# Differential attention for eight sequences: twelve interleaved steps per sequence, and queries and keys as high and low bf16 parts

## The diff under test

The four score banks now serve scores only. Two further banks (job_ps) take all other TensorE products, and the turning and value buffers shrink from two banks to one each. All other work is cut into pieces, each placed in one of the twelve score steps of a sequence: the projections of sequence b+1 and the closing work of b-1 run among the scores of b. The order is written out for sequences -1 to B+1, where pieces that do not exist are left out; a loop covers 2 to 5, two at a time. Queries and keys are biased into float32 buffers; GpSimd writes their bf16 high part (adding zero) and their low part, and a score is three bf16 matmuls in place of one float32 matmul. Queries, keys and values are double-buffered, and the factors of the mix are found once for a quad instead of once for a pair.

```diff
-        tr_ps, pv_ps = bank("tr_ps", 2), bank("pv_ps", 2)
+        tr_ps, pv_ps, job_ps = bank("tr_ps"), bank("pv_ps"), [bank(f"job_ps{i}") for i in range(2)]
...
+        q_raw, keys_raw = sb("q_raw", [P, KT, L]), sb("keys_raw", [P, KT, 2, L])
+        zero = sb("zero", [P, 1])
+        q, keys, v = split_ring("q", [P, KT, L]), split_ring("keys", [P, KT, 2, L]), ring(2, "v", [P, NT, VW])
...
-        def over_sequences(eng, early, heads, late):
-
-
-
-            for f in early:
-                f(0)
-            heads(0, none, lambda f: f(1))
-            with eng.Fori(1, B - 1) as b:
-                heads(b, lambda f: f(b - 1), lambda f: f(b + 1))
-            heads(B - 1, lambda f: f(B - 2), none)
-            for f in late:
-                f(B - 1)
+        by_tile = lambda ps: ps[:].rearrange("p (t c) -> p t c", c=L)
+        by_head = lambda t, half: t[:].rearrange("p i (g h d) -> p g i h d", g=2, d=VD)[:, half]
+        over_d = lambda t: t.rearrange("p i (h o) -> p i h o", o=1).to_broadcast([P, NT, 8, VD])
+        exists = lambda b: not isinstance(b, int) or 0 <= b < B
+
+        def wait_for(eng, sem, count):
+
+            if not (isinstance(count, int) and count <= 0):
+                eng.wait_ge(sem, count)
+
+        def over_sequences(eng, sequence):
+
+            sequence(-1, 1)
+            sequence(0, 0)
+            sequence(1, 1)
+            with eng.Fori(1, B // 2 - 1) as i:
+                for par in range(2):
+                    sequence(2 * i + par, par)
+            sequence(B - 2, 0)
+            sequence(B - 1, 1)
+            sequence(B, 0)
+            sequence(B + 1, 1)
...
+            def free(b, bank, s):
+
+                for back in range(3):
+                    for at, ahead, freed in reversed(FREED[bank]):
+                        if (back or at < s) and exists(b - back + (1 if ahead else -1)):
+                            pe.wait_ge(*freed(b - back))
+                            return
+
...
+            def project(b, s, w, n, bank):
+                if exists(b + 1):
+                    free(b, bank, s)
+                    pe.wait_ge(xt_lo, 2 * (b + 2))
                     for u in range(2):
                         m = 2 * n + u
                         for t in range(KT):
-                            last = split_matmul(pe, ps[:, u * L:(u + 1) * L], [y[:, t, m * P:(m + 1) * P] for y in w],
+                            last = split_matmul(pe, job_ps[bank][:, u * L:(u + 1) * L], [y[:, t, m * P:(m + 1) * P] for y in w],
                                                 [y[:, t, :] for y in xt], u + t == 0, t == KT - 1, check=False)
                     last.then_inc(projected, 1)
...
+                        pe.wait_ge(q_split, 2 * (b + 1))
+                        pe.wait_ge(keys_split, 2 * (b + 1))
+                    wait_for(pe, exp_done, UNITS * b + u0 - SLOTS + 2)
                     i = 0 if n == 0 else 1
                     width = 2 * (i + 1) * P
                     for g, h in enumerate((0, 1) if n == 0 else (n - 1,)):
-                        for _, p, _, ps, _ in pair:
-                            m, row = divmod(heads_of(p)[h], ROWS)
-                            rs = slice(row * VD, (row + 1) * VD)
-                            pe.matmul(ps[:, g * width:(g + 1) * width], q[rs, m, i * P:(i + 1) * P],
-                                      keys[rs, m, :, 0:(i + 1) * P], start=(g == 0), stop=False, skip_group_check=True)
+                        for w, (x, y) in enumerate(PARTS):
+                            for _, p, ps, _ in pair:
+                                m, row = divmod(heads_of(p)[h], ROWS)
+                                rs = slice(row * VD, (row + 1) * VD)
+                                pe.matmul(ps[:, g * width:(g + 1) * width], q[par][x][rs, m, i * P:(i + 1) * P],
+                                          keys[par][y][rs, m, :, 0:(i + 1) * P], start=(g + w == 0), stop=False, skip_group_check=True)
...
+            def sequence(b, par):
+                jobs = ((lambda: turn_x(b, 0),), (lambda: turn_x(b, 1),), (lambda: turn_back(b, 0),),
+                        (lambda: project(b, 3, k.w_q, 0, 1),),
+                        (lambda: turn_back(b, 1), lambda: project(b, 4, k.w_q, 1, 1)),
+                        (lambda: project(b, 5, k.w_k, 0, 0),), (lambda: turn_attention(b, 0),), (lambda: turn_attention(b, 1),),
+                        (lambda: project(b, 8, k.w_k, 1, 1),), (lambda: project_values(b),),
+                        (lambda: project_out(b, 0),), (lambda: project_out(b, 1),))
+                for quad in range(QUADS):
+                    c, _, cq = quad_ago(b, par, quad, 1)
+                    for n in range(3):
+                        score(b, par, quad, n)
+                        if n == 0:
+                            values(*quad_ago(b, par, quad, 2))
+                        else:
+                            turn(c, 2 * cq + n - 1, 0)
+                        for job in jobs[3 * quad + n]:
+                            job()
+                        if n:
+                            turn(c, 2 * cq + n - 1, 1)
+            over_sequences(pe, sequence)
...
+            def weigh(b, par, quad):
+
+                if exists(b):
+                    dve.wait_ge(exp_done, UNITS * b + 6 * (quad + 1))
+                    step = Steps(dve, c_steps, 2 * (QUADS * b + quad))
+                    first, second = (total[r][par][:, 2 * quad:2 * quad + 2] for r in range(2))
+                    step(dve.reciprocal(c[quad % 2][:], second))
+                    step(dve.scalar_tensor_tensor(c[quad % 2][:], first, k.neg_lam[:], c[quad % 2][:], ALU.mult, ALU.mult))
...
+            def sequence(b, par):
+                def first_steps(quad):
+                    tops(b, quad, 0)
+                    c, cpar, cq = quad_ago(b, par, quad, 1)
+                    weigh(c, cpar, cq)
+                    mix(c, 2 * cq)
+
+                def second_steps(quad):
+                    tops(b, quad, 1)
+                    c, _, cq = quad_ago(b, par, quad, 1)
+                    mix(c, 2 * cq + 1)
+                first_steps(0)
+                second_steps(0)
+                split_x(b, 0)
+                tops(b, 0, 2)
+                split_x(b, 1)
+                scale(b, par, 0)
+                close(b)
+                first_steps(1)
+                second_steps(1)
+                mean_square(b, 0)
+                scale(b, par, 1)
+                tops(b, 1, 2)
+                mean_square(b, 1)
+                normalise(b, 0)
+                lay_out_keys(b, par, 0)
+                first_steps(2)
+                normalise(b, 1)
+                second_steps(2)
+                split_attention(b, 0)
+                tops(b, 2, 2)
+                split_attention(b, 1)
+                lay_out_keys(b, par, 1)
+                first_steps(3)
+                bias_values(b, par)
+                second_steps(3)
+                add(b, 0)
+                tops(b, 3, 2)
+                add(b, 1)
+                moments(b)
+            over_sequences(dve, sequence)
...
+            def split_queries(b, par, n):
+                if exists(b + 1):
+                    pool.wait_ge(q_done, KT * (b + 1) + 2 * n + 2)
+                    hi, lo = (y[:, 2 * n:2 * n + 2, :] for y in q[1 - par])
+                    pool.tensor_tensor(hi, q_raw[:, 2 * n:2 * n + 2, :], zero[:].rearrange("p (a c) -> p a c", a=1).to_broadcast([P, 2, L]), ALU.add).then_inc(q_hi, 1)
+                    pool.wait_ge(q_hi, 2 * (b + 1) + n + 1)
+                    pool.tensor_tensor(lo, q_raw[:, 2 * n:2 * n + 2, :], hi, ALU.subtract).then_inc(q_split, 1)
+
+            def split_keys(b, par, n):
+                if exists(b + 1):
+                    pool.wait_ge(keys_done, KT * (b + 1) + 2 * n + 2)
+                    hi, lo = (y[:, 2 * n:2 * n + 2] for y in keys[1 - par])
+                    pool.tensor_tensor(hi, keys_raw[:, 2 * n:2 * n + 2], zero[:].rearrange("p (a r c) -> p a r c", a=1, r=1).to_broadcast([P, 2, 2, L]), ALU.add).then_inc(keys_hi, 1)
+                    pool.wait_ge(keys_hi, 2 * (b + 1) + n + 1)
+                    pool.tensor_tensor(lo, keys_raw[:, 2 * n:2 * n + 2], hi, ALU.subtract).then_inc(keys_split, 1)
+
+            def sequence(b, par):
+                if exists(b - 2):
+                    pool.wait_ge(var_ready, b - 1)
+                    pool.tensor_tensor(rstd[:], var[:], k.neg_half[:, 0:NT], ALU.pow).then_inc(rstd_ready, 1)
+                split_queries(b, par, 0)
+                if exists(b - 1):
+                    root(b, 0)
+                    root(b, 1)
+                split_queries(b, par, 1)
+                split_keys(b, par, 0)
+                if exists(b - 1):
+                    pool.wait_ge(res_loaded, 16 * b)
+                    pool.tensor_tensor(res[:], res[:], row_of(k.b_o, NT), ALU.add).then_inc(biased, 1)
+                split_keys(b, par, 1)
+            over_sequences(pool, sequence)
```

(196 more changed lines are left out.)

261 lines of the change are left out of this document (67 added, 194 removed).

## What the kernel has to compute

```python
# _L1_attn_ref: B = 8, T = 256, E = 512, H = 16, Hkv = 8, hd = 16
q = (x @ Wq + bq).reshape(B, T, 2 * H, hd).transpose(0, 2, 1, 3)
k = (x @ Wk + bk).reshape(B, T, 2 * Hkv, hd).transpose(0, 2, 1, 3)   # then repeated twice
v = (x @ Wv + bv).reshape(B, T, Hkv, 2 * hd).transpose(0, 2, 1, 3)   # then repeated twice
scores = jnp.einsum('bhtd,bhsd->bhts', q * hd ** (-0.5), k)          # causal mask added
probs = softmax(scores).reshape(B, H, 2, T, T)
aw = probs[:, :, 0] - lam * probs[:, :, 1]
attn = jnp.einsum('bhts,bhsd->bhtd', aw, v)
attn = attn * rsqrt(mean(attn * attn, -1) + EPS) * g_subln * (1.0 - LAMBDA_INIT)
x = layernorm(x + attn.reshape(B, T, E) @ Wo + bo)
```

## The kernel as it stood

| what | value |
|---|---|
| median of 3 runs | 2945.26 us (2941.18 to 2953.71) |
| the profiled execution, its time | 2952.55 us |
| its span | 2950.7 us |
| mean granted TensorE clock over the span | 0.892 |
| PE / DVE / ACT / POOL busy over the span | 82% / 66% / 37% / 28% |
| attention layer, first bias addition of a sequence to the last store issued | 1590.7 to 2232.1 us |

### One profiled run, no edit

How to read it: one execution, slowest core, us unless ns; L and a number is a source line. 1 busy time by engine, 2 the same in 40 slices (tenths; PEclk the granted TensorE clock), 3 DMA queues, 4 the chain that set the end, 5 groups by cost and what they waited for, 6 DMA issues and landing times. The chain is left out here.

```text
span 2950.7 us, 58445 instructions
## 1 busy us (share of the span) xinstructions
PE 2420.1 (82%) x20777; PEld 1732.9 (59%) x20777; DVE 1944.3 (66%) x3864; ACT 1085.9 (37%) x2600; POOL 839.3 (28%) x740
## 2 busy tenths in 40 slices
PE   4699999999999999957455878888861688988888
PEld 4587777787878787833223444444431566666666
DVE  6556666657565756548785555665556887878884
ACT  3444434343434343433342554554442321122121
POOL 0044444443444444432121011111112432223331
PEclk8899999999999999979767887777775899999999
DMA  5400000000000000043131000000002400000000
GB/s 187 149 1 1 22 0 21 0 21 8 14 21 0 21 0 15 0 145 111 55 119 65 1 22 21 21 21 21 21 15 86 129 22 22 22 21 17 23 1 15
DMA packets 59518, 109.24 MB, mean 37 GB/s; under 512 B 4436, under 2 KB 13808, under 8 KB 58640
## 3 DMA queue, kind: packets, MB, share of 16 engines
q1 hardware_dynamic: 59408, 107.75, 10.6%
HBM read 86.77 MB, written 20.97 MB: 37 GB/s over the span
## 5 line engine op out<-in xcount | busy, mean ns | idle before, releaser
L130 PE MATMUL bc_ps<-xt_hi,win_hi 128*128 128x256 bf16 x1024 | 279.9, 273 | 0.0
L130 PE MATMUL bc_ps<-xt_lo,win_hi 128*128 128x256 bf16 x1024 | 279.9, 273 | 0.0
L130 PE MATMUL bc_ps<-xt_hi,win_lo 128*128 128x256 bf16 x1024 | 279.8, 273 | 0.0
L727 POOL TENSOR_TENSOR ys_lo<-y,ys_hi 128x256 bf16<-128x256 f32 x128 | 86.0, 671 | 609.8 <-ACT ys_hi L598 609.8
L722 POOL TENSOR_TENSOR mixs_lo<-mix,mixs_hi 128x768 bf16<-128x768 f32 x128 | 210.7, 1646 | 135.2 <-ACT mixs_hi L594 135.2
L591 ACT ACTIVATE decay<-decay 128x768 f32<-128x768 f32 x128 | 108.2, 846 | 297.4 <-DVE decay L631 297.4
L1537 DVE TENSOR_REDUCE at_neg_top<-at_s_ps 128x2 f32<-128x512 f32 (+1 forms) x192 | 122.1, 684 | 115.8 <-PE at_s_ps L1366 115.7
L618 DVE TENSOR_TENSOR xv_lo<-xz_ps,xv_hi 128x256 bf16<-128x256 f32 x128 | 54.2, 423 | 216.3 <-ACT th L589 216.3
L616 DVE TENSOR_TENSOR bc_lo<-bc_ps,bc_hi 128x512 bf16<-128x512 f32 x128 | 88.4, 691 | 138.9 <-ACT bc_hi L586 135.6
L130 PE MATMUL xz_ps<-win_lo,xt_hi 128*128 (+1 forms) x1024 | 178.1, 219 | 0.0
L130 PE MATMUL xz_ps<-win_hi,xt_lo 128*128 (+1 forms) x1024 | 178.1, 219 | 0.0
(11 more groups left out here) (409 smaller groups left out, 7724.5 us busy)
## 6 DMA issues: line engine op xcount, KB each, us to landing
in_rows<-in_L_attn_W_in_dram SPq DMA_DIRECT2D x16, 1024.0 KB, 5.5
out_rows<-in_L_attn_W_out_dram SPq DMA_DIRECT2D x4, 1024.0 KB, 11.8
x_sb<-in_x_dram SPq DMA_DIRECT2D x8, 512.0 KB, 4.4
res<-in_x_dram SPq DMA_DIRECT2D x8, 512.0 KB, 3.7
x_scratch<-res SPq DMA_DIRECT2D x8, 512.0 KB, 2.8
cx_x<-x_scratch SPq DMA_DIRECT2D x8, 512.0 KB, 4.7
cx_c<-in_ctx_dram SPq DMA_DIRECT2D x8, 512.0 KB, 5.6
cx_res<-x_scratch SPq DMA_DIRECT2D x8, 512.0 KB, 3.8
```

What stands on the lines that cost most here:

```text
L130: last = pe.matmul(out, lhs[i], rhs[j], start=start and n == 0, stop=stop and n == len(PARTS) - 1, skip_group_check=not check)
L727: pool.tensor_tensor(ys[1][:], y[:], ys[0][:], ALU.subtract).then_inc(y_lo, 1)
```

## On the chip

The edit saved 2.6% of the run time.

The kernel after takes 2871.12 us (median of 4 runs, 2865.76 to 2874.72) against 2948.06 us before (4 runs): a ratio of 0.9739, with an interval of 0.9711 to 0.9766. It is 77 us faster, inside the range of 2785 to 2905 us, 26 us above the predicted time.

What follows compares the result with a forecast made beforehand. In the attention layer no engine was full and each waited for another. Eight sequences gaining 15 us each, 120 us, less about 20 for fill and drain, gave 100 us: 2845 us, between 2785 and 2905.

Steps and rivals of the forecast that it cites:

- The main cause, the interleaving: Attention layer: projections among score steps keep ScalarE and VectorE working through 14 us; the normalising chain leaves between sequences.
- off the path: GpSimd in the attention layer: about 14 us of splitting per sequence, expected not to lengthen the period.
- the period: Attention layer, per sequence: in-order waits between three engines needing 40 to 53 us each make about 60 us.
- The allowance: Attention layer: in-order waits between three engines, on top of TensorE's 53 us, in a period of about 60 us.
- The 2 us that VectorE was to save: VectorE in the attention layer: about 2 us of small operations saved.
- Eight times 15 us less than 20 us: Attention layer: eight sequences gain 120 us; longer fill and drain give back about 20, leaving 100 us.
- filling and draining: Sequences -1, B and B+1 of the attention layer: mostly idle engines there give back about 20 us.
- The three bf16 passes: Attention scores on TensorE: three bf16 passes instead of float32 save about 3 of some 49 us of full speed.
- The way in which it was to end slower: Interleaved stream holds TensorE at clock 0.55: 84 us per sequence, 72 us more, 3035 us with drain; slower 0.10.

## Review

### Why the prediction was right in its time, and where a step of it missed

**The main cause, the interleaving, was right.** The prediction said that the projections, put among the score steps, would let the other engines work while TensorE projects, and that the chain of normalising would no longer stand between sequences. With the interleaved order, its added banks, double buffers and merged small operations, but with float32 scores and so without splits, the kernel took 2822.98 us against 2948.01 us: a ratio of 0.9566 (0.9541 to 0.9592), 125 us faster. The whole change gained 77 us (2871.12 against 2948.06 us). So the interleaving made the gain, and the rest of the change, the splits with the bf16 scores, took 48 us of it back. In the profile, a sequence in the middle of the layer, from its first row maximum to that of the next, went from 77.7 to 65.2 us, and TensorE's granted clock there from 0.78 to 0.86. The banks, the buffers and the merged operations were not tried apart from the order that uses them.

**The step that failed: GpSimd's splits were put "off the path".** The prediction gave GpSimd some 14 us of work per sequence, which fits an engine that has room (after the change it was busy 21.7 us of 65.2 per sequence), and priced it at nothing. But while GpSimd splits or adds its bias, VectorE's mixes stand still: each multiplies and adds two SBUF operands, and takes 346 or 475 ns alone and up to 2489 or 2555 ns beside GpSimd. Over eight sequences the mixes took 157.0 us instead of 95.2, and the 40 of the 256 that are longer than alone all ran beside a split or GpSimd's bias. VectorE's busy time per sequence was to fall by 2 us; it rose from 45.4 to 53.2. TensorE then waits for the mixes, 69.8 us over the layer. Without the splits, the low parts left out and TensorE's three passes kept, the kernel took 2812.79 us. With the same GpSimd instructions put back on buffers that nobody reads, it took 2861.89 us. So it is the work of GpSimd itself that costs some 50 us, not the scores' dependence on it. With every split done twice it took 2968.77 us, and the whole gain was gone.

The Trainium skill states this in "SBUF — State Buffer", section "Who interferes with whom": "A DVE instruction with two SBUF inputs contends with a GpSimd instruction that reads SBUF". The trace agrees: the mixes stretch to over 2.4 us. The same section of the Trainium skill says that tensor_reduce never contends on trn2; the row maxima, read from PSUM, stayed at 671 to 693 ns through the layer, which fits.

**Why the period came out at 65 us and not at 60.** The forecast was 53 us of TensorE, at a clock of 0.85 to 0.9, and about 7 us of waits. In the six middle sequences TensorE was busy 54.6 us of 65.2, at 0.86. So its work and its clock were sized well, and the waits were 10.6 us. Without the splits a sequence took 58.1 us, with 6.2 us of waits, at a clock of 0.92, and with GpSimd's instructions back on the unread buffers 65.3 us. The allowance was about right for engines that wait for each other in order; the 7 us that the splits add had no place in it. Without splits TensorE waited 25.7 us (float32 scores) and 30.8 us (three passes) for mixes over the layer, instead of 69.8. The 2 us that VectorE was to save hardly came: without splits it was busy 45.0 us per sequence, and 45.4 before.

**The sum, term by term.** Eight times 15 us less than 20 us was forecast, 100 us. Measured in the profiled executions: 97.4 us less in the stretch with scores, 7.3 us more filling and 3.6 us more drain, 86.5 us in all. Without the splits that stretch was 436.6 us, 145.9 less than before. So the new order with three passes was worth 26 us more than the forecast 120, in part because a sequence before took 77.7 us and not 75; filling and draining cost 11 us, 9 less than forecast; and the splits, put at nothing, cost 48.5 us. 100 + 26 + 9 - 48.5 = 86.5. That the time came out 26 us from the forecast and inside the range is in part luck: two terms that were too cautious made up for most of the one that was left out.

**The three bf16 passes** were to save about 3 us of TensorE per sequence, and did. A score step of 512 columns took 0.82 us instead of 1.13 at full clock. Without splits, TensorE was busy 54.4 us per sequence at a clock of 0.94 with float32 scores and 51.9 us at 0.92 with three passes: an estimated 51.1 and 47.7 us of full speed. In the kernel's time this shows as 10 us, between 2822.98 us and 2812.79 us, and the intervals overlap (0.9541 to 0.9592 and 0.9504 to 0.9568), so that gain is not shown. The splits cost more than the passes save.

**The way in which it was to end slower**, TensorE held at the low clock, did not come: the clock rose. What did make it slower in a run was the split itself: added to the old order of work, without the interleaving, the kernel took 3028.47 us, 1.0269 (1.0243 to 1.0295) of before, because TensorE waited 77.2 us for the low parts of the keys, eight times. In the interleaved order that wait came once, for 5.1 us. That the double buffer and the early place of the projections hide it was not tried apart.

### What to carry to other kernels

Spare time on GpSimd did not make its work free here: it was busy a third of the time, and VectorE's instructions with two SBUF operands stood still beside it. Look at the maximum, not the median, of VectorE's durations beside a GpSimd burst. Where a change has two parts, price each by itself: here one gained 125 us and the other lost 48, and the total hid both. Take a period from like points of successive sequences: the whole stretch divided by eight gives 60.6 us here, which mixes in a short first and a short last sequence and hides that those in the middle took 65.2.

### What the runs showed of the hardware

In a burst of GpSimd instructions without a gap, VectorE finished about one mix per instruction: four mixes, 1.7 us of work alone, took 8.0 us beside four GpSimd instructions of 1.15, 1.94, 2.12 and 2.52 us, and each mix ended 0.1 to 0.3 us after one of the four. It works the other way too. With the splits in the old order, GpSimd's high split of the keys took 2.87 to 2.88 us the seven times that VectorE's normalising of the attention, of two SBUF operands, ran at its start, and 1.89 us the other nine times. The normalising itself began beside a low split of the queries and took 1.52 us, against 1.22 us in the kernel before (timeline of the kernel with the splits in the old order):

```profile
1767.96 1.52 DVE L1593 TENSOR_TENSOR at_attn<-at_attn,at_rms 128x1024 f32<-128x1024 f32 x1
1768.35 2.88 POOL L1631 TENSOR_TENSOR at_keys_hi<-at_keys_raw,at_zero 128x1024 bf16<-128x1024 f32 x1
1771.31 2.12 POOL L1633 TENSOR_TENSOR at_keys_lo<-at_keys_raw,at_keys_hi 128x1024 bf16<-128x1024 f32 x1
1773.38 1.89 POOL L1631 TENSOR_TENSOR at_keys_hi<-at_keys_raw,at_zero 128x1024 bf16<-128x1024 f32 x1
1775.35 2.12 POOL L1633 TENSOR_TENSOR at_keys_lo<-at_keys_raw,at_keys_hi 128x1024 bf16<-128x1024 f32 x1
```

A root of 16 columns on GpSimd took 2.9 us, where the high split of 512 columns took 1.04.
